# A gated cross-attention block: unrolled, raw input transposed, its first two groups run as a pipeline over eight tiles

## The diff under test

- The device loop goes; every step is written out, so every wait is on a constant.
- The input is no longer normalised on VectorE. Raw x is transposed. A product of a centring matrix (which holds the RMS scale too) with Wq takes the mean out of the weights, and the row's factor r1 goes into the query's rotary tables of the group, on GpSimd.
- The factor of a context row goes into the key's rotary tables and the gate of the values, instead of into the context; its mean square is taken by ScalarE with a running sum. Batch 0 and the tails of all batches are loaded and prepared first, the other batches later.
- Groups 0 and 1 are one pipeline over eight tiles; a tile's probability tail is transposed together with the query three tiles later. The products of values and output weights exist for two batches at a time: those of batches 2 and 3 are made in steps 3 and 5.
- The ternary W1 is made by |w| > threshold times the sign, the sign from ScalarE.
- `pe`, `dve`, `act`, `pool` and `sp` are TensorE, VectorE, ScalarE, GpSimd and SyncE.
- Mask and minimum of a tile's four heads are one addition over both score banks and one reduction. Scores of the next tile wait for the addition only.

```diff
-                for t in range(NT):
-                    dve.tensor_scalar(xn[:, t, :], x_sb[p][:, t, :], mv1[:, t, 0:1], r1[:, t:t + 1],
-                                      ALU.subtract, ALU.mult).then_inc(xn_done, 1)
+            for k in range(KD):
+                dve.tensor_scalar(centre[:, k, P * k:P * (k + 1)], ident_sb[:], -1.0 / D, scale1[:, k:k + 1],
+                                  ALU.add, ALU.mult).then_inc(centre_set, 1)
...
+                products(bank[:, 0:H * C], [(centre[:, k, P * m:P * (m + 1)], wq_raw[:, k, :]) for k in range(KD)]
+                         ).then_inc(wq_filled, 1)
...
         def _(pool):
...
+            def q_tables(i):
+                rstd(ve1, r1, ln1_var, ln1_rstd, i + 1)
...
+                pool.tensor_tensor(rq_cos_now[p][:], rq_cos[:, pos], r.to_broadcast([P, NT, HC]), ALU.mult)
+                pool.tensor_tensor(rq_sin_now[p][:].rearrange("p t j c -> p t (j c)"),
+                                   rq_sin[:, pos].rearrange("p t j c -> p t (j c)"), r.to_broadcast([P, NT, C]),
+                                   ALU.mult).then_inc(rq_set, 1)
...
         def _(pe):
...
+            def x_T(i):
+                pe.wait_ge(x_in[i % 2], 16 * (i // 2 + 1))
+                for k in range(KD):
+                    t_free(f"x{i}k{k}")
+                    transposed(t_bank(f"x{i}k{k}"), [x_sb[i % 2][:, t, P * k:P * (k + 1)] for t in range(NT)]
+                               ).then_inc(t_filled, 1)
...
-                    dve.tensor_tensor(s[:, 0, :], ps_s[0][:, 0:S], mask_now[:], ALU.add).then_inc(s_first, 1)
-                    for h in range(1, H):
-                        dve.tensor_tensor_reduce(
-                            s[:, h, :], ps_s[h // 2][:, S * (h % 2):S * (h % 2 + 1)], mask_now[:],
-                            1.0, 3.4e38, ALU.add, ALU.min, least[:, h:h + 1])
-                    dve.wait_ge(s_first, i * NT + (t + 1))
-                    dve.tensor_reduce(least[:, 0:1], s[:, 0, :], AX.X, ALU.min).then_inc(s_masked, 1)
+                dve.tensor_tensor(s[:].rearrange("p (a h) s -> p a h s", a=2),
+                                  ps_both[:, :, 0:HP * S].rearrange("p a (h s) -> p a h s", h=HP), bias,
+                                  ALU.add).then_inc(s_masked, 1)
+                dve.wait_ge(s_masked, g + 1)
+                dve.tensor_reduce(s_min[g % 2][:], s[:], AX.X, ALU.min).then_inc(s_least, 1)
...
         def _(pe):
...
+            for g in range(3, 7):
+                scores(g)
+                if g + 2 < 2 * NT:
+                    q(g + 2)
+                q_tail_T(g + 1)
+                main_T(g - 2)
+                attend(g - 3)
+                if g == 3:
+                    pe.wait_ge(v_set, 2)
+                    total_weights(0)
...
         def _(dve):
...
+            for g in range(3, 7):
+                mask_and_min(g)
+                if g + 2 < 2 * NT:
+                    rope(g + 2)
+                q_tail_lo(g + 1)
+                main_lo(g - 2)
+                if g == 4:
+                    weight_scale(0)
+                if g >= 4:
+                    ternary1(g - 4)
+                inverse(g)
+                residual(g - 3)
...
                 p_lo(g + 1)
                 inverse(g + 3)
                 if i + 1 < NG:
                     variances1(i + 1)
                 residual(g)
-                if nxt:
-                    norm1(i + 1, 1 - p)
                 p_lo(g + 2)
```

More of the change, by code:

```diff
@@ L450, in _ @@
-            loop(pool, step)
+            normalise(0)
+            ctx_factor(1, REST, B - 1)
+            rope_add(3)
+            q_tables(1)
+            normalise(1)
+            tail_values(0)
+            rope_add(4)
+            normalise(2)
+            rope_add(5)
+            normalise(3)
+            rope_add(6)
+            normalise(4)
+            tail_values(1)
+            rope_add(7)
+            normalise(5)
+            rstd2(0)
+            normalise(6)
+            low2(0)
@@ new lines, in _ @@
+            normalise(7)
+            low2(1)
+            low2(2)
+            low2(3)
+            q_tables(2)
+            add_b2(0)
+            rope_add(8)
+            for i in range(2, NG):
+                g = NT * i
+                rope_add(g + 1)
+                rstd2(i - 1)
+                rope_add(g + 2)
+                rope_add(g + 3)
+                normalise(g)
+                normalise(g + 1)
+                normalise(g + 2)
+                if i + 1 < NG:
+                    q_tables(i + 1)
+                if has_vw(i):
+                    tail_values((i + 1) // 2)
+                normalise(g + 3)
+                add_b2(i - 1)
+                if i + 1 < NG:
+                    rope_add(g + NT)
@@ new lines, in _ @@
+            att_read(5)
+            tail_hi(5)
+            main_hi(5)
+            exps(7)
+            x_hi(2)
+            norm2(0)
+            vw_hi_part(1, 0)
+            vw_hi_part(1, 1)
+            att_read(6)
+            tail_hi(6)
+            main_hi(6)
+            vw_hi_part(1, 2)
+            x1n_hi(0, 0)
+            x1n_hi(0, 1)
+            gelu(0, 0)
+            gelu(0, 1)
+            att_read(7)
+            tail_hi(7)
+            main_hi(7)
+            for c in range(2, NF):
+                gelu(0, c)
@@ new lines, in _ @@
+            for i in range(2, NG):
+                g = NT * i
+                vw = (i + 1) // 2
+                q_hi(g)
+                nc.scalar.activation(exp_warm[:], neghalf[:, 0:1], ACT.Exp)
+                q_hi(g + 1)
+                norm2(i - 1)
+                q_hi(g + 2)
+                x1n_hi(i - 1, 0)
+                exps(g)
+                x1n_hi(i - 1, 1)
+                q_hi(g + 3)
+                exps(g + 1)
+                exps(g + 2)
+                p_hi(g)
+                exps(g + 3)
+                p_hi(g + 1)
+                gelu(i - 1, 0)
+                gelu(i - 1, 1)
+                p_hi(g + 2)
+                gelu(i - 1, 2)
+                gelu(i - 1, 3)
+                if i + 1 < NG:
+                    x_hi(i + 1)
+                if has_vw(i):
+                    vw_hi_part(vw, 0)
+                gelu(i - 1, 4)
+                gelu(i - 1, 5)
+                if has_vw(i):
+                    vw_hi_part(vw, 1)
+                p_hi(g + 3)
+                gelu(i - 1, 6)
+                gelu(i - 1, 7)
+                if has_vw(i):
+                    vw_hi_part(vw, 2)
@@ L911, in _ @@
-            loop(dve, step)
+            inverse(0)
+            mask_and_min(1)
+            rope(3)
+            q_lo(2)
+            dve.wait_ge(x_in[1], 16)
+            sums1(1, range(NT))
+            variances1(1)
+            inverse(1)
+            k_rotate(1, REST, B - 1, ps_h[1])
+            x_lo(1)
+            value_gates(1, slice(1, B))
+            v_lo_parts(1)
+            mask_and_min(2)
+            vw_lo_part(0, 0)
+            q_tail_lo(3)
+            rope(4)
+            vw_lo_part(0, 1)
@@ new lines, in _ @@
+            variances2(0)
+            mask_and_min(7)
+            ternary1(3)
+            weight_scale(1)
+            tail_lo(5)
+            main_lo(5)
+            shift2(0)
+            residual(4)
+            dve.wait_ge(x_in[0], 32)
+            sums1(2, range(NT))
+            variances1(2)
+            inverse(7)
+            x_lo(2)
+            vw_lo_part(1, 0)
+            vw_lo_part(1, 1)
+            tail_lo(6)
+            main_lo(6)
+            vw_lo_part(1, 2)
+            residual(5)
@@ new lines, in _ @@
+            x1n_lo(0, 0)
+            x1n_lo(0, 1)
+            ternary2(0)
+            residual(6)
+            split_h(0, 0)
+            split_h(0, 1)
+            tail_lo(7)
+            main_lo(7)
+            ternary2(1)
+            split_h(0, 2)
+            ternary2(2)
+            split_h(0, 3)
+            ternary2(3)
+            dve.wait_ge(w_set, 2 * PIECES)
+            for c in range(4, NF):
+                split_h(0, c)
+            rope(8)
+            residual(7)
+            for i in range(2, NG):
+                g = NT * i
+                y = NT * (i - 2)
+                vw = (i + 1) // 2
+                q_lo(g)
+                rope(g + 1)
+                variances2(i - 1)
+                ffn_out(y)
+                mask_and_min(g)
+                q_lo(g + 1)
+                shift2(i - 1)
+                rope(g + 2)
+                ffn_out(y + 1)
+                mask_and_min(g + 1)
+                q_lo(g + 2)
+                rope(g + 3)
+                x1n_lo(i - 1, 0)
+                ffn_out(y + 2)
+                inverse(g)
+                x1n_lo(i - 1, 1)
+                mask_and_min(g + 2)
+                q_lo(g + 3)
+                inverse(g + 1)
+                ffn_out(y + 3)
+                mask_and_min(g + 3)
+                p_lo(g)
+                inverse(g + 2)
+                if i + 1 < NG:
+                    dve.wait_ge(x_in[(i + 1) % 2], 16 * ((i + 1) // 2 + 1))
```

(188 more changed lines are left out.)

1452 lines of the change are left out of this document (653 added, 799 removed).

## The program it belongs to

```python
def reference(x, ctx, mask, g_xattn, g_ffn, rms_scale, q_w, kv_w, out_w, W1, b1, W2, b2):
    # x (4, 1024, 256), ctx (4, 154, 256), mask (4, 154); 4 heads of 64, one key/value head
    ...
    xn, mn = rmsnorm(layernorm(x), rms_scale), rmsnorm(ctx, rms_scale)
    q = einsum('BTD,NDH->BTNH', xn, q_w)
    k, v = einsum('BSD,cKDH->cBSKH', mn, kv_w)
    q, k = rope(q, S + arange(T)) * 64 ** -0.5, rope(k, arange(S))
    probs = softmax(where(mask, einsum(q, k), MASK_FILL))
    x = x + tanh(g_xattn[0]) * einsum(einsum(probs, v), out_w)
    h = gelu(layernorm(x) @ ternary(W1).T + b1, approximate=False)     # 256 -> 1024
    return x + tanh(g_ffn[0]) * (h @ ternary(W2).T + b2)
```

## The kernel as it stood

| what | value |
|---|---|
| median of 3 runs | 353.17 us |
| span of the profiled execution | 350.0 us |
| busy: TensorE / VectorE / ScalarE / GpSimd | 313.3 / 276.2 / 235.6 / 129.7 us |
| VectorE busy from 30 to 100 us | 62.2 us of 70 |
| TensorE busy, granted clock, 100 to 120 us | 20.00 of 20 us, 1.00 |
| TensorE busy, granted clock, 120 to 140 us | 17.89 of 20 us, 0.91 |
| mask and minimum of one head: first head's add, its minimum; another head's both in one, its read-out (mean) | 312, 308; 310, 82 ns |
| low part of 512 columns on VectorE (mean) | 681 ns |

### Its profile

How to read it: one execution, slowest core, us unless ns; L and a number is a source line. 1 busy time by engine, 2 the same in 40 slices (tenths; PEclk the granted TensorE clock), 3 DMA queues, 4 the chain that set the end, 5 groups by cost and what they waited for, 6 DMA issues and landing times.

```text
span 350.0 us, 6845 instructions
## 1 busy us (share of the span) xinstructions
PE 313.3 (90%) x2171; PEld 288.6 (82%) x2171; DVE 276.2 (79%) x855; ACT 235.6 (67%) x595; POOL 129.7 (37%) x151
## 2 busy tenths in 40 slices
PE   8498787669799979997999979997999799999996
PEld 8387666558699969996899969996999689988976
DVE  0668799988978897889797989889798978857443
ACT  0246963299666986599658965697569865896392
POOL 7232399335313450337033612344135504350300
PEclk9789999999899989999899989998999989999999
DMA  6943000100001100110011001010011000100101
GB/s 129 274 129 121 1 2 0 63 0 3 0 2 61 61 2 0 63 61 2 0 60 45 15 0 58 11 51 0 0 63 62 1 0 3 60 2 0 47 16 62
DMA packets 12982, 13.35 MB, mean 38 GB/s; under 512 B 1780, under 2 KB 12396, under 8 KB 12956
## 3 DMA queue, kind: packets, MB, share of 16 engines
q1 hardware_dynamic: 11004, 11.52, 10.3%
q10 hardware_dynamic: 1824, 1.30, 1.5%
q0 software_dynamic: 128, 0.21, 0.7%
HBM read 8.83 MB, written 4.19 MB: 37 GB/s over the span
## 4 chain that ended last, share of the span: by engine, by line
PE 42%; DVE 18%; issue 18%; POOL 12%; ACT 6%; DMA 2%; SPq 0%; POOLq 0%; DVEq 0%; ACTq 0%
PE ps_h L919 14%; PE ps_m L919 11%; PE ps_m L1096 6%; DVE xn L647 5%; POOL prob L405 4%; PE ps_t L927 3%; POOL r L367 3%; POOL q_cos L376 3%; PE ps_s L919 3%; DVE pT_lo L652 2%; DMA w_raw<-in_ctx_tail 2%; DVE w_tern L745 1%; ACT prob L527 1%; PE ps_t L1049 1%; DVE vw_lo L728 1%
## 5 line engine op out<-in xcount | busy, mean ns | idle before, releaser
L376 POOL TENSOR_TENSOR q_cos<-q_cos,q_sin 128x256 f32<-128x256 f32 x32 | 25.9, 808 | 133.7 <-DVE q_sin L704 133.7
L919 PE MATMUL ps_h<-x1nT_hi,w_tern 128*128 128x512 f32 x128 | 58.2, 454 | 0.9 <-ACT hT_hi L556 0.9
L1096 PE MATMUL ps_m<-w_tern,hT_hi 128*128 128x256 f32 x224 | 56.8, 292 | 0.1
L919 PE MATMUL ps_h<-x1nT_lo,w_tern 128*128 128x512 f32 x128 | 54.9, 429 | 0.0
L1096 PE MATMUL ps_m<-w_tern,hT_lo 128*128 128x256 f32 x224 | 54.6, 282 | 0.0
L556 ACT ACTIVATE h_all<-ps_h,b_sb 128x512 f32<-128x512 f32 x64 | 44.1, 689 | 13.1 <-PE ps_h L919 11.6
L527 ACT ACTIVATE prob<-s_neg,s_min 128x154 f32<-128x154 f32 x128 | 52.3, 412 | 0.5 <-DVE s_min L765 0.4
L818 DVE TENSOR_TENSOR hT_lo<-h_all,hT_hi 128x512 fp32r<-128x512 f32 x64 | 41.7, 681 | 6.5 <-ACT hT_hi L556 6.5
L919 PE MATMUL ps_m<-vw_hi,pT_hi 128*128 128x256 f32 (+1 forms) x160 | 46.4, 290 | 0.3 <-DVE pT_lo L652 0.3
L405 POOL TENSOR_TENSOR prob<-prob,p_inv 128x512 f32<-128x512 f32 x32 | 33.4, 1043 | 31.8 <-DVE p_inv L769 31.8
L919 PE MATMUL ps_m<-vw_hi,pT_lo 128*128 128x256 f32 (+1 forms) x160 | 44.6, 279 | 0.0
(11 more groups left out here) (132 smaller groups left out, 830.3 us busy)
## 6 DMA issues: line engine op xcount, KB each, us to landing
x_sb<-in_x SPq DMA_DIRECT2D x8, 512.0 KB, 3.4
out_x<-x_both SPq DMA_DIRECT2D x8, 384.0 KB, 2.5
h_all<-in_w1t SPq DMA_DIRECT2D x1, 1024.0 KB, 16.5
w_raw<-in_w2t SPq DMA_DIRECT2D x1, 1024.0 KB, 5.2
out_x<-x_both SPq DMA_DIRECT2D x8, 128.0 KB, 1.7
w_raw<-in_ctx_main SPq DMA_DIRECT2D x1, 512.0 KB
wo_raw<-in_wo ACTq DMA_DIRECT2D x2, 256.0 KB, 11.1
x_both<-in_wq ACTq DMA_DIRECT2D x1, 256.0 KB, 10.9
```

The source lines that it names most:

```text
L376: pool.tensor_tensor(q[:], q[:], q_sin[t % 2][:], ALU.add).then_inc(q_roped, 1)
L919: m = pe.matmul(dst, lhs, rhs, start=(n == 0), stop=(n == len(pairs) - 1))
L1096: m = pe.matmul(dst, a[:, c, P * t:P * (t + 1)], w[:, c, :], start=(c == 0 and a is hT_hi), stop=(c == NF - 1 and a is hT_lo))
```

## Forecast, written ahead of the run

The prediction took full steps as bound by TensorE and the first 104 us by VectorE. From 353.2 us it took 14 and 13 us and added 4 us: 330 us, stated as 329, 8 in 10 between 317 and 342.

## On the chip

Change in run time: -3.4%.

The changed kernel takes 338.62 us (median of 4 runs, 336.45 to 338.96) where the kernel before took 352.19 us (median of 4): faster, by a ratio of 0.966 with a 95% interval of 0.958 to 0.974. The ratio is taken over fast runs alone, so it isn't that of the two medians; over the later runs the kernel before spreads from 345.33 us (mean granted clock 0.980) to 354.59 us (0.956), and the profiled execution had 0.961. The profiled execution has a span of 336.9 us (350.0 us before).

A forecast was written before the change was run, and what follows sets the result against it.

The forecast's parts named there:

- Full steps: Five steps of four tiles each: taking the next input's normalisations off VectorE saves 2.9 us per step, 14 us in all.
- The prediction's two terms: Per full step, with the normalisations removed: about 2 us less TensorE wait and up to 1.5 us less slow clock.
- its other estimate: A full step's bound from the last attention step, which normalises nothing: 33.4 us, lacking some 1.6 us of the others' work.
- Value products in steps 3 and 5: Value products of batches 2 and 3 move into full steps, each worth about 1.86 us: 4 us come back.
- Mask and minimum: Wide mask and minimum save VectorE about 0.2 us per tile; TensorE isn't waiting there, so nothing was counted.
- Ahead of step 2: First 104 us, VectorE-bound: about 8 us of normalisation and half the splits go, scores start 9 us earlier; 13 us counted.
- The way to the other side: Eight-tile pipeline costs 3 us more per tile, later steps stall on another VectorE piece: 361 us; over 2% slower 0.03.

## Review

### Why the prediction was right about the direction and too hopeful about the size

The forecast was 329 us (317 to 342); the kernel takes 338.6 us, inside that range but with only 13.6 of the 24 us that were forecast. The kernel is faster because the first scores start earlier and because the full steps lost a stall of TensorE behind VectorE's normalisations. By the profiled executions the gain is 13.1 us: 10.0 us ahead of step 2, where the first scores come 11.5 us earlier, and 14.5 us in steps 2 to 6 (five times 2.9 us, as the run without the value products shows it for all five); 11.1 us of that go back to the products of values and output weights in steps 3 and 5, and 0.3 us to the rest. These 11.1 us, where 4 us were counted, are the main cause of the shortfall, and 3 us ahead of step 2 are the second.

**Full steps, 37.4 to 34.5 us: the size was met, in part by luck, and half of the reason was missing.** The prediction said that the normalisations of the next group's input keep TensorE waiting for the low part of tile 2's probabilities, and that the clock falls behind that wait. The steps without value products take 34.4 to 34.5 us. But putting four such operations back at their old place cost only 0.3 us in the steps without value products, because they then took 2.5 us and VectorE has a gap of 2.2 us there. With GpSimd's old order beside them as well (a 1.05 us normalisation of probabilities and a 2.41 us addition of b2) they took 4.3 us, the wait of 2.2 us returned, and the steps took 38.1 us, the kernel 350.9 us. Where GpSimd was idle, in the set-up of the kernel before, four of them took 1.4 us. So some 2.8 of the 4.2 us were time lost beside GpSimd, and without that loss they would, by these numbers, have fitted into the gap.

The 2.9 us are a balance of two: the normalisations together with GpSimd's old order cost 3.6 us (38.1 against 34.5 us: 2.2 us of wait and, with a granted clock of 0.96 over the step, an estimated 1.5 us of slow clock), and the wide mask and minimum took 0.7 us back, since with the mask by head the same steps take 33.7 us. The prediction's two terms, 2 us of wait and up to 1.5 us of slow clock, fit the 3.6 us. It forecast 2.9 us, between these 3.5 us and the 2.4 us of its other estimate: 35.0 us per step, from the 33.4 us of the last attention step and 1.6 us of work which that step lacks and for which it shows no row. That the 2.9 us came true is in part luck, because the mask, counted as nothing, took 0.7 us back. The two edits were not undone in one kernel, and GpSimd's old order alone was not run.

**Value products in steps 3 and 5: mis-sized, 4 us counted, 11 us measured.** The prediction priced the products of values and output weights that moved into these steps by their columns on TensorE, 1.9 us per batch. Without them the steps are 34.5 us and not 39.3 and 40.8 us, and the kernel takes 327.1 us. With all of them made, but in the idle score banks, the steps take 36.8 us and the kernel 332.4 us. So each batch costs 2.3 us, and 2.5 and 4.0 us more because the second product and the last attention product wait, 1.81 and 0.91 us in step 3, for PSUM banks that VectorE frees late, behind its splits of `h`; in step 5 the clock also falls behind the first wait. Three of these splits are themselves 1.81 us longer than in the kernel before, beside GpSimd's addition of b2, and that is the length of the first wait. Whether the wait goes when the addition is moved was not tried by itself: in the run with the normalisations and GpSimd's old order the splits took 1.88 us and the wait did not appear, but TensorE had just waited 2.2 us elsewhere. The step that failed was to price work that moves by its busy time on the bound engine alone, without asking which bank it takes and who empties it.

**Mask and minimum: the sign was wrong.** The prediction said that two wide operations save 0.2 us per tile and that nobody waits. Mean durations bear that out (312, 3 x 392 and 308 ns against two of 794 ns), but the short operations overlap and need 1.16 us to the start of the next one, the wide ones 1.53 us. With the mask by head the span of the kernel falls from 336.9 to 332.7 us, of which 0.7 us lies in each of steps 2, 4 and 6; the 1.0 us ahead of step 2 is no more than that mark moves between runs whose edits don't touch it. The wide form's earlier release of the score banks doesn't make up for it.

**Ahead of step 2: 13 us counted, 10 us measured, and only by the early start.** The prediction added an earlier start, some 9 us, to VectorE work saved. The first scores come at 21.4 us and not 32.8 us, 11.5 us earlier. Delaying the first transposition until all context was there (6.5 us of wait) moved the first scores by 7.6 us and step 2 by 6.9 us, so the early start is worth nearly its length; what brought the other 3.9 us of it was not tried, and work saved in the set-up can be part of it. Behind the first scores the saved work is not seen. From there to the first FFN output of step 2 VectorE is busy for 63.8 us of 72.4 us, where it was 62.9 us of 71.0 us before: what the normalisations and half of the splits left free, other work took. The trace shows one piece of it. The product that scales b2 takes 2.47 us instead of 0.35 us, beside a GpSimd operation, and stands in the chain that ended last:

```profile
25.80 2.39 DVE b_gated L908
```

How much the keys of the later batches and the wide mask take was not tried.

**The way to the other side**, a pipeline that costs more per tile and a new VectorE piece that stalls the later steps, came half true: the stall came, in two steps of five, but from the first scores to step 2, where the prediction feared 3 us more for each of eight tiles, the kernel is only some 1.5 us longer. The 361 us given for this way don't follow from its terms: 24 us on the sum of 330 us make 354 us, and the stall had no price of its own.

### What to carry to other kernels

Work that moves into a full step is priced by the bank or buffer that it occupies and by what stands ahead of whoever empties it; by busy time alone it looked like 1.9 us and cost 4.8 to 6.3 us. A run of short operations is timed from start to start, not by adding their durations. And before an operation is blamed for its length, look at what the other engines run beside it: 4.2 us of normalisation needed only 2.5 us when GpSimd did something else, and 1.4 us when it did nothing.

### What the runs showed of the hardware

Some VectorE operations between SBUF tensors stand still beside long GpSimd operations. The four normalisations of 256 columns took 4.29 us beside a 1.05, a 0.42 and a 2.41 us operation (the longest single one in that run 2.47 us), 2.49 us beside shorter ones, and 1.38 us, from 18.89 us in the kernel before, beside none. A product of 256 columns that scales b2 took 2.47 us, from 25.71 to 28.18 us, just while GpSimd ran one operation from 25.64 to 28.03 us; before the change the same product took 0.35 us. And with the normalisations gone, the collision moved on to the next in line: three splits of `h`, 1.88 us in the kernel before, take 3.10 us in step 2 and 3.69 us in step 3, with single ones up to 2.50 us (VectorE's lines of `hT_lo`, before and after: minimum/median/maximum in ns):

```profile
L818 DVE TENSOR_TENSOR hT_lo<-h_all,hT_hi x64: 673/682/692, 92.5 to 343.3; 128x512 fp32r<-128x512 f32 x64
```

```profile
L796 DVE TENSOR_TENSOR hT_lo<-h_all,hT_hi x64: 673/681/2497, 82.2 to 330.4; 128x512 fp32r<-128x512 f32 x64
```

The Trainium skill, page "SBUF — State Buffer", section "Who interferes with whom", says that GpSimd shares a pair of SBUF ports with VectorE, that a VectorE instruction with two SBUF inputs contends with a GpSimd instruction that reads SBUF, as does one in a two-port mode, which `tensor_scalar` can enter, and that whichever starts first holds the pair for its whole length while the other is blocked and not slowed. The traces agree: the 2.47 us product starts 0.07 us after GpSimd's operation and ends 0.15 us after it, and operations that read PSUM stay at their length (the low part of 512 columns of probabilities: 687 ns before, 685 ns after). The statistics of a tile, with one SBUF input, also keep their 0.43 us inside GpSimd's 2.39 us addition (at 152.39 us after the change, as at 159.25 us, where GpSimd is idle).

The clock falls behind some waits of TensorE and not behind others like them: step 3 (waits of 1.81 and 0.91 us) kept a granted clock of 1.00, step 5 (1.81 and 0.87 us) fell to 0.70 over 4 us, and in the run whose first transposition waited for all context it was step 3 that fell, to 0.65 over 4 us, and took 40.4 us, while step 5 kept 1.00 and took 39.3 us. What decides it stays open.
